# Octet 0's bands ahead of own rows 2 and 3 in an eight-core depthwise convolution block

### What is the reference?

```
def block(x):                                   # x: 32 x 128 x 32 x 32
    n = group_norm(x, groups=32, eps=1e-5)
    x3, x5, x7 = dw(n, w3, b3, 1), dw(n, w5, b5, 2), dw(n, w7, b7, 3)
    x_out = einsum('bchw,oc->bohw', concat([x3, x5, x7], 1), w_pw) + b_pw
    g = mean(x_out, axis=(2, 3))
    weights = softmax(mish(g @ w_a1.T + b_a1) @ w_a2.T + b_a2)
    return x + einsum('bk,bkchw->bchw', weights, stack([x3, x5, x7], 1))
```

### What was edited?

Octet 0's bands are issued after own row 1. Own rows 2 and 3 follow them, as two transfers with a semaphore each, where one transfer of 1 MB was. ScalarE evicts each convolution of octet 0 ahead of its other work on octet 1; VectorE runs row 1 of quarter 3 before the deviations of quarter 2; GpSimd computes the scale of quarter 3 one step earlier; and TensorE's hooks for octet 1's statistics and transposes, and some later ones, move to later matmuls.

```diff
-        x_in[0][2] = x_in[0][3]
...
             load_x(0, range(1, 2))
-            sp.dma_start(x_slot(0)[:, 2:NJ, :], t["x_rows"][0, 2:NJ, :, :].rearrange("j p x -> p j x")).then_inc(x_in[0][NJ - 1], 16)
             load_bands(0)
+            load_x(0, range(2, NJ))
             load_x(1)
...
+            evict(0)
             corners(0)
-            evict(0)
+            evict(1)
             row_sums(1, 1)
-            evict(1)
+            evict(2)
             row_sums(1, 2)
-            evict(2)
+            evict(3)
             place(1, 0)
+            evict(4)
+            place(1, 2)
             row_sums(1, 3)
-            evict(3)
-            place(1, 2)
             row_means(1)
...
             feature_sums_own()
+            scales(3)
             feature_sums_first()
-            scales(3)
             means_first()
...
             row_strips(2, slice(0, NJ))
+            row_stats(3, 1)
             deviations(2)
             product_sums(1)
             variances(2)
-            row_stats(3, 1)
             row_stats(3, 2)
...
-                if at == (1, 1):
+                if at == (2, 0):
                     group_means(1)
-                if at == (1, 3):
+                if at == (2, 3):
                     group_vars(1)
-                if at == (3, 1):
+                if at == (4, 2):
                     turn(1, 0)
-                if at == (3, 3):
+                if at == (4, 3):
                     turn(1, 1)
-                if at == (4, 1):
+                if at == (5, 2):
                     turn(1, 2)
-                if at == (5, 0):
+                if at == (5, 3):
                     turn(1, 3)
-                if at == (5, 3):
+                if at == (6, 2):
                     turn(1, 4)
...
-                if at == (13, 2):
+                if at == (14, 2):
                     turn(3, 2)
...
-                if at == (15, 1):
+                if at == (15, 3):
                     gather_means(1)
-                if at == (15, 3):
+                if at == (16, 0):
                     hidden_first()
```

More of the change, by code:

```diff
@@ L590, in _ @@
             reach_part(2)
+            evict(0)
             corners(0)
-            evict(0)
+            evict(1)
             row_sums(1, 1)
-            evict(1)
+            evict(2)
             row_sums(1, 2)
-            evict(2)
+            evict(3)
             place(1, 0)
+            evict(4)
+            place(1, 2)
             row_sums(1, 3)
-            evict(3)
-            place(1, 2)
             row_means(1)
+            evict(5)
+            place(1, 4)
             row_squares(1, 1)
-            evict(4)
-            place(1, 4)
-            evict(5)
+            evict(6)
             row_squares(1, 2)
-            evict(6)
             corners(1)
+            evict(7)
+            place(2, 0)
             row_squares(1, 3)
             row_variances(1)
-            evict(7)
-            place(2, 0)
             evict(8)
+            place(2, 1)
             row_sums(3, 0)
             row_means(3)
-            place(2, 1)
             evict(9)
             place(2, 2)
+            corners(2)
             row_squares(3, 0)
@@ L621, in _ @@
             evict(10)
-            corners(2)
             corners(3)
```

### What did one profiled run look like?

How to read it: one execution, slowest core, us unless ns; L and a number is a source line. 1 busy time by engine, 2 the same in 40 slices (tenths; PEclk the granted TensorE clock), 3 DMA queues, 4 the chain that set the end, 5 groups by cost and what they waited for, 6 DMA issues and landing times.

```text
span 72.0 us, 1368 instructions; the slowest of 8 cores (70.0 to 72.0 us)
## 1 busy us (share of the span) xinstructions
PE 59.8 (83%) x430; PEld 56.9 (79%) x430; DVE 49.7 (69%) x113; ACT 44.0 (61%) x116; POOL 37.5 (52%) x67
## 2 busy tenths in 40 slices
PE   4999399928998999993899899999999999996000
PEld 4998299918988999991999797789999999995000
DVE  2954192795585977099999999625797696987600
ACT  3990533381695999986999434510685999990000
POOL 6900500499643999969889819000000549369500
PEclk9999995599999999999999999999999999999965
DMA  0895999999999999999969689799940198999981
GB/s 3 263 188 186 308 296 301 310 284 344 330 342 299 298 294 341 360 315 344 312 216 201 102 214 268 242 331 176 330 165 0 6 122 90 112 141 112 214 310 60
DMA packets 7766, 16.42 MB, mean 228 GB/s; under 512 B 848, under 2 KB 3408, under 8 KB 7760
## 3 DMA queue, kind: packets, MB, share of 16 engines
q1 hardware_dynamic: 6896, 14.97, 70.1%
q0 software_dynamic: 720, 1.31, 14.9%
q10 hardware_dynamic: 144, 0.07, 0.3%
HBM read 13.13 MB, written 3.41 MB: 230 GB/s over the span
## 4 chain that ended last, share of the span: by engine, by line
PE 38%; DMA 24%; DVE 15%; SPq 12%; issue 4%; DVEq 1%
PE ps L1300 32%; DMA stage<-x_rows_dram 24%; DVE bn L848 8%; SPq L437 7%; SPq L455 5%; DVE bands L965 3%; DVE stage L1061 1%; PE ps L1103 1%; DVE xn L890 1%; DVE stat L855 1%; PE ps L1121 1%; PE ps L1191 1%; PE ps L1111 1%; PE ps L1177 1%; PE ps L1184 1%
## 5 line engine op out<-in xcount | busy, mean ns | idle before, releaser
L1300 PE MATMUL ps<-bands,xT 128*128 128x192 f32 (+1 forms) x256 | 40.8, 306 | 1.6 <-DMA bands<-bands_dram 1.6
L1300 PEld LDWEIGHTS ps<-bands,xT 128*128 128x128 f32 x256 | 36.4, 188 | 2.1 <-issue 1.8
L848 DVE BATCH_NORM_STATS2 bn<-stage 128x6 f32<-128x512 f32 x24 | 15.4, 682 | 2.9 <-DMA stage<-x_rows_dram 2.9
L822 POOL DMA_DIRECT2D out_dram<-stage x5 | 4.5, 905 | 14.2 <-DVE stage L1061 14.2
L1157 PE MATMUL ps<-pack_b_sb,xn 128*128 128x128 f32 x54 | 9.6, 317 | 0.3 <-DVE xn L890 0.3
L1157 PEld LDWEIGHTS ps<-pack_b_sb,xn 128*128 128x128 f32 x54 | 8.0, 167 | 0.7 <-DVE xn L890 0.6
L422 ACT COPY xT<-ps 128x512 f32<-128x512 f32 (+2 forms) x12 | 5.9, 495 | 3.4 <-PE ps L1157 3.4
L1061 DVE SCALAR_TENSOR_TENSOR stage<-ps,wt,stage 128x256 f32<-128x256 f32 (+1 forms) x10 | 5.9, 590 | 1.8 <-ACT stage L558 1.3
L546 ACT COPY y_own<-ps 128x384 f32<-128x384 f32 x12 | 5.6, 474 | 1.8 <-PE ps L1300 1.8
L1309 PE MATMUL ps<-ones_sb 128*128 128x128 f32 x36 | 5.7, 333 | 1.0 <-POOL ones_sb L660 1.0
L1309 PEld LDWEIGHTS ps<-ones_sb 128*128 128x128 f32 x36 | 5.5, 246 | 1.0 <-POOL ones_sb L660 1.0
(11 more groups left out here) (103 smaller groups left out, 75.8 us busy)
## 6 DMA issues: line engine op xcount, KB each, us to landing
stage<-x_rows_dram SPq DMA_DIRECT2D x12, 512.0 KB, 15.1
out_dram<-x_tiles_dram SPq DMA_DIRECT2D x2, 640.0 KB, 9.8
bands<-bands_dram SPq DMA_DIRECT2D x8, 140.0 KB, 10.3
stage<-x_rows_dram SPq DMA_DIRECT2D x4, 256.0 KB, 11.4
stage<-x_rows_dram SPq DMA_DIRECT2D x1, 1024.0 KB, 10.7
bands<-bands_dram SPq DMA_DIRECT2D x8, 110.0 KB, 11.3
out_dram<-stage POOLq DMA_DIRECT2D x3, 256.0 KB, 4.3
xT<-xT SPq DMA_DIRECT2D x2, 288.0 KB, 6.6
```

What stands on the lines that cost most here:

```text
L848: last = nc.vector.bn_stats(bn6[:, q, j, half, :], x_slot(q)[:, j, half * 512:half * 512 + 512])
L1300: ins = nc.tensor.matmul(pairs[:, :, places, :], xT[:, c, parity, m * BC:m * BC + P], rhs, start=(n == 0), stop=(n == 3))
```

### How long did it take before?

| what | value |
|---|---|
| measured times, 3 runs | 73.74, 73.71, 76.04 us (median 73.74) |
| time of the profiled execution | 73.74 us |
| span of its slowest core (core 3) | 72.0 us |
| spans of all cores | 70.0 to 72.0 us |
| busy on core 3: TensorE, VectorE, ScalarE, GpSimd | 59.8, 49.7, 44.0, 37.5 us |
| mean DMA rate on core 3 | 228 GB/s |

### What happened to the run time?

The kernel now needs 1.8% more time.

The changed kernel took 75.32 us (median of 12 runs, 74.25 to 76.26), the kernel before 73.72 us (median of 12, 72.83 to 76.40). The ratio is 1.0182, 95% interval 1.0122 to 1.0241: slower, by 1.3 us on 73.72 us by this ratio and by 1.6 us by the medians; whether it is slower by over 2% stays unclear. The profiled execution after took 74.25 us, the fastest of the 12, with a span of 72.4 us on its slowest core (core 0) and 70.9 to 72.4 us over the cores. Runs that the chip disturbed are left out of every ratio and of every mean span.

The account below looks back on a forecast made before the run. TensorE was taken to bound the kernel from about 16 us on, held by three arrivals. Early gains turn into waiting, then about 0.9 us for deviations, 0.3 us of it replacing another wait: about 0.6 us longer, 74.3 us, range 73.0 to 75.4.

Parts of the forecast that it names:

- The bands' wait goes, and little of it is kept: Before the first convolution: the 1.64 us wait for octet 0's bands goes, but the convolution starts only near 16.2 us.
- The scale on GpSimd comes late and the transposes with it: At octet 1's first transpose: scale ends at 23.2 us instead of 20.9, transpose near 24.0 us, TensorE waits about 0.8 us.
- Quarter 2's rows hold TensorE until 34.38 us as before: At quarter 2's statistics: they come no earlier, so TensorE goes on at 34.38 us, its early gain turned into waiting.
- Row 1 of quarter 3 ahead of the deviations costs 0.9 us, 0.3 us of it given back: At quarter 2's variances: matmuls wait about 0.9 us behind that row; 0.3 us of it replaces the next statistics wait.
- The strongest way to the other side: Quarter 2's rows land over 1 us earlier, so the bands' and most of the statistics' wait fall away: 72.3 us.

Follow-up runs that it names:

- the later half alone: Kernel before with only row 1 of quarter 3 ahead of the deviations, quarter 3's scale earlier and the three last hooks later: 74.19 us, ratio 1.0221.
- both costs undone: Changed kernel with GpSimd's scale of rows 1 to 3 ahead of the strips' tree and quarter 3's row 1, scale and three last hooks as before: 72.91 us.

### Why was the prediction right in direction and short in size?

The prediction was 74.3 us with a range from 73.0 to 75.4 us, some 0.6 us of loss; 75.32 us was measured, at a loss of 1.3 us by the ratio, so it lies in the range with 0.08 us to spare. The main cause has two halves. GpSimd computes the scale of own rows 1 to 3 only after the edge strips of all own rows, so rows that land 2.3 us later (strips from 15.21 us, not 12.91) hold up octet 1's transposes (22.87 us, not 21.42). And the later half of the change adds waits of its own on TensorE: for quarter 2's deviations (0.35 us), which VectorE now computes behind row 1 of quarter 3, and at the gate's hooks near the end of the list (0.45 and 0.16 us). With the scale moved ahead of the strips' tree and the later half taken out, the new load order kept, the kernel took 72.91 us beside 74.59 us for the whole change on the same chip; their ratios to the kernel before were 1.0079 (interval 0.9975 to 1.0184) and 1.0344. Below, times without a core are means over the eight cores of one profiled execution.

- **The bands' wait goes, and little of it is kept.** Right: 1.52 us of waiting for bands per core became 0, and the first convolution started 0.59 us earlier, because the placed transposes are waited for 1.23 us in place of 0.24. The reason given, VectorE's statistics of own row 2 ahead of that placement, shows on six cores, where they wait 0.29 to 1.64 us for the row. The start came near 14.7 us, not the 16.2 us that was forecast from the slowest core of the kernel before.
- **The scale on GpSimd comes late and the transposes with it.** Right in mechanism: variances ready at 19.35 us on core 0, scale begun at 21.28 us. The wait at the transpose was forecast at 0.8 us and is 1.73 us. The transpose was forecast for 24.0 us (24.2 us by its own rows, as 1.00 us lay between the scale's end at 20.92 us and the transpose) and came at 22.87 us, 1.1 us earlier, but TensorE reached it 2.1 us earlier than forecast, at 21.14 us and not 23.2. With the scale alone moved ahead of the tree that wait was 0.70 us and the last convolution ended 0.72 us earlier.
- **Quarter 2's rows hold TensorE until 34.38 us as before**, so that nothing is lost up to there. Wrong: TensorE came to the means of quarters 1 and 2 at 33.79 us, 0.59 us later than before. The step took the slowest core of one execution (1.40 us of wait) for the kernel; the mean over the cores was 0.72 us. After the change VectorE's statistics are not waited for there at all; TensorE is late from octet 1's transposes and waits 0.30 us for ScalarE's statistics. The early gain did not become a wait for data; what came late was TensorE itself.
- **Row 1 of quarter 3 ahead of the deviations costs 0.9 us, 0.3 us of it given back.** Right in mechanism, mis-sized: the wait is 0.35 us in the whole change, where TensorE comes late. In the kernel before with only the later half changed, where TensorE comes early, the same wait was 0.84 us. Up to the means of quarter 3 the delay grew only from 0.59 to 0.66 us, where 0.6 us were forecast for this stretch.
- **Missing from the sum:** the hooks that moved last. The last transpose group of octet 3 went from (13,2) to (14,2). ScalarE's list has its placement ahead of the copy of the replicated hidden weights, so TensorE waits 0.45 us at (14,3) for that copy. Two later hooks bring 0.16 us for channel means. Behind the means of quarter 3 the delay thus grew by 0.62 us, from 0.66 to 1.28 us; without the later half these waits were 0.
- **That the forecast came near is partly luck.** Of the 1.28 us by which the last convolution ended later, 0.59 us arose where the forecast had nothing, 0.07 us where it had 0.6 us, and 0.62 us where it had nothing again. The first two misses nearly cancel.
- **The halves do not add up.** The earlier half alone (load order, octet 1's hooks and ScalarE's order) moved the last convolution by 0.70 us, the later half alone by 0.85 us, both together by 1.28 us. These marks are from single executions; the kernel with only the later half reached the means of quarters 1 and 2 at 32.62 us and the kernel before at 33.20 us, by the same list up to there, so any one of these numbers is uncertain by about 0.6 us. Over several executions, the mean spans of cores with a mean granted clock of 0.98 or more grew by 0.99, 1.19 and 1.53 us against the kernel before on the same chip, so the two halves share some of their waiting.
- **The strongest way to the other side** was quarter 2's rows landing over a microsecond earlier. VectorE waited for such a row near 28 to 30 us on six cores before and on one after, but VectorE itself was later there, so this does not show that the rows landed earlier. The wait of TensorE for VectorE's statistics did shrink, and the late transposes had taken its place.

ScalarE's new list (evictions first; octet 2's placements and some corner sums move too, which the excerpt of the diff leaves out) was not tried alone; with the load order alone changed the last convolution ended at 65.54 us, and with ScalarE's list and octet 1's hooks changed as well at 65.47 us, which is no difference.

### What carries over to other kernels?

When a load moves behind another, follow every engine that consumes it, also one that is idle half of the time: here GpSimd, 52% busy, had one small operation (0.87 us) queued behind work on the late rows, and that operation gates TensorE. Before a hook is moved later, read the consuming engine's list: an operation in order behind the moved one is moved too. Sum waits over all cores rather than on the slowest one, whose waits may be its own, and compare cores at the same granted clock.

### What did the runs show that was not expected?

The slowest core is often one whose clock fell. In one execution of the kernel before with only the later half changed, the mean granted clock went from 0.945 (core 0, span 72.8 us) to 0.997 (core 4, 70.6 us), on the same program: core 0 had waited 0.89 us for the deviations, and its clock was 0.50 from 34 to 40 us. In six of the eight profiled executions the slowest core had such a stretch behind 8 us; in the profiled execution of the change, which was the fastest of 12, only core 6 did, and a core at full clock was as slow.

These stretches often came behind a wait, but a wait of the same length did not always bring one. Behind the wait for normalised rows near 22 us the clock fell on 1 of 8 cores with the change, on 2 in another execution of it (waits of 1.03 to 2.12 us in both), on 3 with the earlier half alone (1.04 to 2.12 us) and on 4 with the load order alone (2.30 to 2.35 us), but on none with both costs undone (0.7 us). With the load order alone, the last convolution ended at 66.43 us on the four cores where it fell and at 64.65 us on the other four. How much of the measured loss goes through the clock was not tested apart.

The kernel before had medians of 73.72, 72.98 and 75.11 us in three sessions with one and the same code. Between the change and the kernel with both costs undone, run side by side, TensorE's waits from 14 us on differ by 1.62 us, the end of the last convolution by 1.69 us and the times by 74.59 - 72.91 = 1.68 us. That they agree so well is in part chance, since one of the two executions has three cores with a clock that fell and the other none: on cores at full clock the ends differ by 1.34 us.
